# Where a mixture-of-experts loop reads its expert numbers and turns the rows of its next slot

**Profiler page.** One profiled execution on the slowest core, in us unless ns is written; L12 is line 12 of the kernel. 1 busy time (PEld: TensorE's weight loads), 2 busy tenths in 40 slices (PEclk: granted clock), 3 DMA queues, 4 the chain that ended last, 5 costly groups with the idle time before them and its releaser, 6 DMA issues.

```text
span 1584.1 us, 44361 instructions
## 1 busy us (share of the span) xinstructions
PE 1278.3 (81%) x13752; PEld 1070.3 (68%) x13753; DVE 1198.1 (76%) x3621; ACT 741.1 (47%) x1472; POOL 587.8 (37%) x616
## 2 busy tenths in 40 slices
PE   2863666666666627999999999999999999999655
PEld 1342444444444426888888888888889889999654
DVE  5379999999999876777777777777777777777544
ACT  1364555464555613444444444444444444444333
POOL 0046555656556551333333333333333333333200
PEclk9566565666656658999999999999999999999866
DMA  6021323323233211221111111111111111111299
GB/s 174 25 94 44 117 101 100 107 96 119 100 100 105 73 51 48 70 60 45 42 44 44 42 44 42 45 42 44 44 42 42 39 37 37 41 41 34 83 394 372
DMA packets 94498, 127.65 MB, mean 81 GB/s; under 512 B 17178, under 2 KB 65586, under 8 KB 94456
## 3 DMA queue, kind: packets, MB, share of 16 engines
q1 hardware_dynamic: 64248, 72.00, 14.8%
q0 software_dynamic: 17280, 34.13, 6.0%
q10 hardware_dynamic: 12928, 20.97, 3.6%
HBM read 57.42 MB, written 54.65 MB: 71 GB/s over the span
## 4 chain that ended last, share of the span: by engine, by line
PE 66%; DVE 14%; issue 7%; ACT 6%; DMA 5%; DVEq 1%; SPq 1%; POOL 1%; ACTq 0%; POOLq 0%
PE banks L587 9%; PE banks L596 8%; PE banks L597 8%; PE banks L595 8%; PE banks L589 8%; PE banks L588 8%; PE banks L550 4%; DMA arena<-expert_out 3%; PE banks L520 3%; DVE arena L796 3%; PE banks L534 3%; ACT arena L704 2%; ACT arena L687 2%; DVE small L796 1%; DVE bn L863 1%
## 5 line engine op out<-in xcount | busy, mean ns | idle before, releaser
L1203 POOL DMA_INDIRECT expert_out<-arena x284 | 293.1, 1032 | 606.5 <-DVE arena L799 558.7
L597 PE MATMUL banks<-weights,arena 128*128 x2272 | 399.9, 219 | 0.0
L595 PE MATMUL banks<-weights,arena 128*128 x2272 | 399.9, 219 | 0.0
L596 PE MATMUL banks<-weights,arena 128*128 x2272 | 399.9, 219 | 0.0
L749 ACT ACTIVATE arena<-banks 128x1024 f32<-128x1024 f32 x284 | 290.7, 1024 | 182.8 <-PE banks L589 181.5
L796 DVE TENSOR_TENSOR arena<-arena 128x1024 f16<-128x1024 f32 (+2 forms) x325 | 362.9, 1117 | 11.0
L1182 POOL DMA_INDIRECT sorted_rows<-arena,pos x256 | 262.1, 1024 | 286.9 <-issue 157.6
L1124 DVE CAST arena<-arena 128x1024 f16<-128x1024 f32 x284 | 200.4, 706 | 200.0 <-ACT arena L749 199.9
L587 PE MATMUL banks<-arena,weights 128*128 128x256 f16 (+1 forms) x1504 | 336.7, 248 | 3.1 <-issue 0.5
L588 PE MATMUL banks<-arena,weights 128*128 128x256 f16 (+1 forms) x1504 | 335.6, 247 | 0.0
L589 PE MATMUL banks<-arena,weights 128*128 128x256 f16 (+1 forms) x1504 | 335.6, 247 | 0.0
(11 more groups left out here) (142 smaller groups left out, 1834.8 us busy)
## 6 DMA issues: line engine op xcount, KB each, us to landing
arena<-sorted_rows SPq DMA_DIRECT2D x284, 66.0 KB
arena<-in_x SPq DMA_DIRECT2D x32, 512.0 KB
residual<-arena SPq DMA_DIRECT2D x32, 512.0 KB, 3.0
arena<-expert_out SPq DMA_DIRECT2D x32, 512.0 KB, 6.8
out<-arena ACTq DMA_DIRECT2D x32, 512.0 KB, 6.1
expert_out<-arena POOLq DMA_INDIRECT x284
residual<-in_L_ffn_W ACTq DMA_DIRECT2D x8, 512.0 KB, 10.1
sorted_rows<-arena,pos POOLq DMA_INDIRECT x256
```

Source lines behind the costliest of these rows:

```text
L595: pe.matmul(o, a, hi, start=False, stop=False, skip_group_check=True)
L596: pe.matmul(o, b, hi, start=False, stop=False, skip_group_check=True)
L597: return pe.matmul(o, a, lo, start=False, stop=c == FC - 1, skip_group_check=True)
L1203: pool.indirect_dma_start(tokens_dram[:, :], bass.IndirectOffsetOnAxis(ap=row_in[s][:, n, TOKEN:TOKEN + 1].bitcast(U32), axis=0), expert_o ...
```

**Timings so far.**

| what | value |
|---|---|
| median of 3 runs | 1591.28 us (1591.14 to 1591.82) |
| profiled execution: time / span of the trace | 1585.91 us / 1584.1 us |
| TensorE busy between 700 and 1200 us (paired) | 493.01 of 500 us, granted clock 1.00 |
| TensorE busy between 1230 and 1500 us (unpaired) | 251.02 of 270 us, granted clock 0.98 |
| VectorE / ScalarE busy between 700 and 1200 us | 382.04 / 240.44 us |
| "issue" in the chain that ended last | 7% of the span |
| first matmul of layer 1 in five slots on end (chain of waits) | 1001.19, 1007.72, 1013.77, 1019.86, 1025.92 us |
| gelu / high half / low half of one expert | 1.02 / 0.71 / 1.23 us |

**Task.**

```python
def _L0_ffn_ref(x, Wr, br, ln_g, ln_b, W1, b1, W2, b2):
    ...
    probs = jax.nn.softmax(logits, axis=-1)
    top_p, top_idx = jax.lax.top_k(probs, TOP_K)
    weights = top_p / top_p.sum(axis=-1, keepdims=True)
    ...
    xe = xn[None, :, :] * ln_g[:, None, :] + ln_b[:, None, :]
    h = jax.nn.gelu(jnp.einsum('end,edh->enh', xe, W1) + b1[:, None, :], approximate=False)
    y = jnp.einsum('enh,ehd->end', h, W2) + b2[:, None, :]
    ...

x = x + _L0_conv_ref(_ln_c(x), L0_conv_w1, L0_conv_b1, L0_conv_w2, L0_conv_b2)
t = _to_tokens(x)
t = t + _L0_ffn_ref(_ln_t(t), L0_ffn_Wr, L0_ffn_br, L0_ffn_ln_g, L0_ffn_ln_b, L0_ffn_W1, L0_ffn_b1, L0_ffn_W2, L0_ffn_b2)
x = _from_tokens(t, x)
```

**Change tried.** The turn of the next slot's tiles, with the two conversions, moves from ahead of layer 1 to between its two experts, on all three engines. The expert numbers of the next slot are read between layer 1 and layer 2 instead of ahead of the slot; since layer 2 of the slot before still needs its own, there are three sets of registers instead of two. The first slot's numbers are read ahead of the loop.

```diff
-            chosen = [[[pe.alloc_register(f"expert{r}{n}{m}") for m in range(2)] for n in range(HALVES)] for r in range(2)]
+            chosen = [[[pe.alloc_register(f"expert{r}{n}{m}") for m in range(2)] for n in range(HALVES)] for r in range(3)]
+
             def read_experts(i, s):
-                packed = pe.value_load(table[0:1, bass.ds(i * ENTRY + s, 1)])
+                packed = pe.value_load(table[0:1, bass.ds(i * ENTRY + (s // UNROLL * ENTRY + s % UNROLL), 1)])
                 for n in range(HALVES):
                     for m in range(2):
-                        pe.reg_alu(chosen[s % 2][n][m], packed, EXPERT_DIGIT[n][m], ALU.arith_shift_left)
+                        pe.reg_alu(chosen[s % 3][n][m], packed, EXPERT_DIGIT[n][m], ALU.arith_shift_left)
...
-            def layer1(i, s, paired):
+            def layer1(i, s, paired, turn_next):
                 r = s % 2
                 pe.wait_ge(xl_ready, upto(i, s, more=1))
                 for m in range(2):
+                    if m == 1 and turn_next:
+                        turn_tile(i, s + 1)
                     wait(pe, gelu_ready, upto(i, s, 2, m - 1))
...
                 for s in range(slots):
-                    read_experts(i, s)
+                    layer1(i, s, paired, turn_next=not (last and s == slots - 1))
                     if not (last and s == slots - 1):
-                        turn_tile(i, s + 1)
-                    layer1(i, s, paired)
+                        read_experts(i, s + 1)
                     if not (first and s == 0):
                         layer2(i, s - 1, paired if s else paired_last)
...
             turn_tile(0, 0)
+            read_experts(0, 0)
             round_of_tiles(0, True, True, first=True)
...
-            def gelu(i, s):
+            def gelu(i, s, turn_next):
                 for m in range(2):
+                    if m == 1 and turn_next:
+                        high_x(i, s + 1)
                     act.wait_ge(h_ready, upto(i, s, 2, m + 1))
...
-                    if not (last and s == slots - 1):
-                        high_x(i, s + 1)
-                    gelu(i, s)
+                    gelu(i, s, turn_next=not (last and s == slots - 1))
...
-            def split(i, s):
+            def split(i, s, turn_next):
                 r = s % 2
                 for m in range(2):
+                    if m == 1 and turn_next:
+                        low_x(i, s + 1)
                     dve.wait_ge(gelu_ready, upto(i, s, 2, m + 1))
...
-                    if not (last and s == slots - 1):
-                        low_x(i, s + 1)
-                    split(i, s)
+                    split(i, s, turn_next=not (last and s == slots - 1))
```

More of the change, by code:

```diff
@@ L551, in turn_tile @@
                 mm.then_inc(tile_turned, 1)
-            chosen = [[[pe.alloc_register(f"expert{r}{n}{m}") for m in range(2)] for n in range(HALVES)] for r in range(2)]
+            chosen = [[[pe.alloc_register(f"expert{r}{n}{m}") for m in range(2)] for n in range(HALVES)] for r in range(3)]
             def read_experts(i, s):
-                packed = pe.value_load(table[0:1, bass.ds(i * ENTRY + s, 1)])
+                packed = pe.value_load(table[0:1, bass.ds(i * ENTRY + (s // UNROLL * ENTRY + s % UNROLL), 1)])
                 for n in range(HALVES):
                     for m in range(2):
-                        pe.reg_alu(chosen[s % 2][n][m], packed, EXPERT_DIGIT[n][m], ALU.arith_shift_left)
+                        pe.reg_alu(chosen[s % 3][n][m], packed, EXPERT_DIGIT[n][m], ALU.arith_shift_left)
                 for n in range(HALVES):
                     for m in range(2):
-                        pe.reg_alu(chosen[s % 2][n][m], chosen[s % 2][n][m], (E - 1) * EXPERT_BYTES, ALU.bitwise_and)
+                        pe.reg_alu(chosen[s % 3][n][m], chosen[s % 3][n][m], (E - 1) * EXPERT_BYTES, ALU.bitwise_and)
             def address(expert, block, low, last_first):
@@ L579, in layer1 @@
                 for m in range(2):
+                    if m == 1 and turn_next:
+                        turn_tile(i, s + 1)
                     wait(pe, gelu_ready, upto(i, s, 2, m - 1))
                     for n in range(1 if paired else HALVES):
-                        at = [[address(chosen[r][n][m], c, low, True) for low in range(2)] for c in range(FC)]
+                        at = [[address(chosen[s % 3][n][m], c, low, True) for low in range(2)] for c in range(FC)]
                         part = slice(0, HALVES * P) if paired else slice(n * P, (n + 1) * P)
@@ L604, in layer2 @@
                     for n in range(1 if paired else HALVES):
-                        at_b2 = address(chosen[r][n][m], B2_BLOCK, 0, False)
-                        at = [[address(chosen[r][n][m], FC + c, low, False) for low in range(2)] for c in range(FC)]
+                        at_b2 = address(chosen[s % 3][n][m], B2_BLOCK, 0, False)
+                        at = [[address(chosen[s % 3][n][m], FC + c, low, False) for low in range(2)] for c in range(FC)]
                         bias = weight(at_b2, B2_BLOCK, 0, False)
```

**Effect.** The kernel now needs 2.6% less time.

| what | before | after |
|---|---|---|
| median | 1591.21 us (1590.77 to 1591.82, 4 runs) | 1549.03 us (1548.55 to 1554.22, 4 runs) |
| profiled execution: time / span | 1585.91 / 1584.1 us | 1549.10 / 1547.3 us |
| ratio after / before | | 0.9742, 95% interval 0.9721 to 0.9763 |

The account below looks back on a forecast made before the run. The expert stage was taken as bound by TensorE. From 1591.3 us, 31 us (29 paired, 2 unpaired) came off, about 1560 us; 2 us went back for the branch: 1562 us, range 1548 to 1582 with 8 chances in 10.

Parts of the forecast that it names:

- the hole at a slot's start: TensorE ahead of turns and layer 1: waits for issue from expert load and eight register operations, 0.44 us a slot.
- nine register additions: Issued between layer 1 and layer 2 without a hole, so TensorE's sequencer was said to run ahead by more than those.
- the sequencer's lead is worth twice the time: Behind layer 1's matmuls of 256 columns, which take twice as long as those of layer 2, the lead covers twice the time.
- the gain would lie in the paired slots: About 0.3 us for each of 96 paired slots, 29 us.
- in the unpaired ones the hole would mostly move: 46 unpaired slots, layer 1 issuing at layer 2's pace: only 0.05 us gained each, 2 us.
- the share a paired slot gets back: Gain expected in each of 96 paired slots: about 0.3 us.
- The 2 us taken back for the branch at each round's end: Loop branch at each round's end: 2 us added back to the forecast time of about 1560 us.
- the turns cost the same in the middle of layer 1: Turns moved from ahead of layer 1 into its middle: no change in cost.
- The low half of the rows: VectorE makes it later, by 1006.15; layer 1 wants it at 1007.1 at the earliest; about 1 us stays.
- The way to the other side: Slower case: load bare ahead of layer 2, turns draining the array; 0.1 us a slot more, 1605 us; slower 0.08.

**Why the prediction was right, and which term was too small.**

The main cause of the 42 us: TensorE's sequencer runs ahead of the array by a fixed number of matmuls, 17 in these traces, and the read of a slot's expert numbers (a load from SBUF and the unpacking, 1.05 us of the sequencer in a paired slot) uses that lead up. Behind the 0.055 us matmuls of layer 2, where the kernel before had the read, 17 matmuls are 0.93 us, too little for the read and the address work behind it. Behind the 0.11 us matmuls of a paired layer 1 they are 1.84 us, and all is hidden. With only the read moved the kernel took 1548.1 us, as with the full change (1549.0 us); with the load taken out of the loop, every slot given the first slot's experts and all else left as before, 1536.8 us. The second cause is the round's end: the branch of the loop takes the sequencer 0.51 us, and in the kernel before it stood right ahead of the read.

- That the hole at a slot's start came from the load and the unpacking together, with the address work bare behind them, was right: the trace has them as 0.47 us (load with its address) and 0.56 us (six operations, 0.75 us for eight) of the sequencer. The lead for it was the seam between layer 1 and layer 2, where no hole was seen. The prediction spoke of nine register additions there; the trace has two register instructions ahead of the first matmul of a layer and the others between later matmuls, so that seam proved less than it was taken for. The conclusion held all the same: with the load taken out of the loop the hole inside a round closed.
- That the sequencer's lead is worth twice the time behind matmuls that take twice as long was right: 1.84 us against 0.93 us.
- That the gain would lie in the paired slots, and that in the unpaired ones the hole would mostly move, was right: 38.5 us less in 96 paired slots, 2.9 us less in 46 unpaired ones (forecast: 29 and 2 us). Inside a round the unpaired slots gained nothing once they had settled (6.30 to 6.32 us before, 6.28 to 6.36 us after, from 1270 us on), so the 2 us forecast there came out for another reason, the round's end. With all slots in the unpaired form, the two orders were 10 us apart, 1598.4 and 1608.5 us.
- The mis-sized term is the share a paired slot gets back: 0.3 us was forecast, 0.40 us measured. Inside a round a paired slot went from about 6.08 us to 5.74 us, 0.34 us, near the forecast; the slot across a round's end went from 6.53 us to 5.74 us, 0.79 us. The runs showed that all of the hole can be hidden: even with a second load and four more register operations, the step in a paired slot grew only from 0.11 to 0.20 us.
- The 2 us taken back for the branch at each round's end were wrong, and with the wrong sign. Before, the first slot of a round had 0.60 us ahead of the turns where other paired slots had 0.12 to 0.22 us, for the branch had used 0.51 us of the lead and the read found 8 matmuls ahead of it instead of 17; after, all paired slots were 5.74 us apart, round ends among them. That is 0.45 us more in some 15 paired slots, an estimate of 7 us of gain. What gives it is that branch and read now stand apart; the load alone does not explain it: with the load taken out and the unpacking left behind the branch, a paired slot across a round's end still took 6.14 us against 5.74 us.
- The outcome, 1549.0 us, lies only 1 us inside the lower end of the forecast's range: the mechanism was right, the size of the gain was 29 us forecast and 42 us measured.
- That the turns cost the same in the middle of layer 1 holds, and they cost less than the trace of before seemed to say: with the read alone moved they took 0.22 us ahead of layer 1, as in its middle. The 0.45 us before included 0.23 us of waiting for the instructions behind them.
- The low half of the rows was in time. The forecast was about 1 us of slack, and 0.88 us were measured: in the kernel after, VectorE ends it at 1010.05 + 0.42 = 1010.47, and layer 1 starts at 1011.35. This is its row:

```profile
1010.05 0.42 DVE L799 TENSOR_TENSOR arena<-banks,arena 128x256 f16<-128x256 f32 x1
```

- The way to the other side (the load bare ahead of layer 2, the turns draining the array) came true in half: the read is bare in unpaired slots, mostly 0.52 to 0.60 us from matmul to matmul, but that only equals what was lost there before, and the turns drain nothing.

Two parts of the change must be told apart. Moving the read is the gain. Moving the turns and conversions adds nothing to it (1549.0 us with both, 1548.1 us with the read alone), and without the read's move it costs 20 us (1610.4 us), since the turns then no longer stand in the hole of the read.

How long the lead is stands in the trace. Count the matmuls that start between the first instruction of a read and the end of the layer that it stands behind: in the changed kernel there are 17 for every slot but two at the start, 1.84 us behind a paired layer 1 and 0.93 us behind an unpaired one; in the kernel before there are 17 for 117 of 142 slots, 0.93 us behind layer 2, and mostly 8 for the first slot of a round. The hole follows from it. In an unpaired slot of the changed kernel near 1302 us the read took 1.23 us and the two address instructions behind it 0.24 us until the matmul started, together 1.47 us; less 0.93 us that leaves 0.54 us from the last matmul of layer 1 to the first of layer 2, and the rows of that slot have 0.53 us (1303.31 - 1302.78). In a paired slot the same work, 1.05 and 0.24 us, stays under 1.84 us. The Trainium skill, "Advanced Engine Details and Errata", section Engine Queue Depths, says that TensorE's queue holds 64 instructions. By that, 32 matmuls with their weight loads could be waiting, an estimate; the traces have 17, about half of it, and what they show decides. That the count is the same behind fast and slow matmuls fits a limit that the sequencer had reached behind both.

**What to carry to other kernels.**

A value loaded into a register of the engine that sets the time is work of its sequencer, and so are the operations that unpack it and the branch of a loop. Where the lead is a fixed number of matmuls, as here, it is worth most behind slow (wide) ones: put the read there, and keep it apart from the branch, so that each has a lead of its own. Look at the sequencer's rows before you guess at them, and read idle time marked "issue" as a question about what the sequencer did just before, not about the instruction that it stands ahead of. Where idle time is marked "issue" on both sides of a small instruction, that instruction may be cover and not cost: here, moving it away alone made the kernel slower.

**What the runs showed of the hardware that was not expected.**

After a load of one 32-bit word from SBUF TensorE's sequencer started its next instruction 0.36 us later (the record of the load is 0.30 us long), and each register operation of the unpacking took it 0.093 us (record: 0.032 us). So six to eight such operations cost more than the load that they unpack. The loop's branch, counter and jump, took 0.51 us until the load behind it began. The sequencer's lead was 17 matmuls with their weight loads, behind matmuls of 0.055 and of 0.11 us alike.

Two matmul turns of 128 x 128 in f32 hold the array only 0.22 us in a full stream, though the profile shows 0.38 to 0.43 us for the pair.

GpSimd's second scatter of a slot (the first stays at 0.97 to 0.98 us) became slower with no change to it. Before:

```profile
1004.26 1.05 POOL L1203 DMA_INDIRECT expert_out<-arena  x1 [0.30 <-issue]
```

After:

```profile
1009.30 1.89 POOL L1206 DMA_INDIRECT expert_out<-arena  x1 [0.30 <-issue]
```

It runs from 1009.30 to 1011.19, and VectorE has a subtraction, the low half and the next cast in that stretch. Which of them, if any, stretches it was not tried: the first scatter runs beside a cast too and keeps its 0.98 us. It does not hang on the place of the turns: with the read alone moved the two scatters took 1.20 and 1.68 us, with the turns alone moved 0.97 and 1.05 us. GpSimd waits for VectorE again afterwards, so the time doesn't see it.
